# Folding the first expanding MLP into the linear attention's state, with text and image tokens in separate tiles

**Trace summary.** The page is one execution under the profiler, slowest core; times in us unless marked ns, Lnnn a source line. Parts: engine busy times, 40 slices in busy tenths (PEclk is TensorE's granted clock), DMA queues, the critical chain, the costliest instruction groups (busy, mean ns, idle before and its releaser), DMA issues. The chain is left out here.

```text
span 3062.8 us, 54181 instructions
## 1 busy us (share of the span) xinstructions
PE 2541.7 (83%) x14441; PEld 2012.6 (66%) x14442; DVE 1745.5 (57%) x4741; ACT 1119.4 (37%) x2283; POOL 912.7 (30%) x1109
## 2 busy tenths in 40 slices
PE   4996699958887887619999999985787766999996
PEld 2975599946776666507767676752676555777773
DVE  6785366635566666635555555549898653333335
ACT  2264233314444444313333333331675122333332
POOL 0043111133335555552222222220234561222220
PEclk6996799978888888759999999995898558999995
DMA  4973200059411111131111111115001311111104
GB/s 139 307 207 106 74 14 13 13 165 307 141 29 40 40 40 50 49 115 46 48 46 46 46 46 48 47 50 166 7 1 39 125 55 38 37 37 36 37 30 143
DMA packets 203196, 231.70 MB, mean 76 GB/s; under 512 B 18589, under 2 KB 186303, under 8 KB 202331
## 3 DMA queue, kind: packets, MB, share of 16 engines
q1 hardware_dynamic: 180540, 184.73, 20.9%
q0 software_dynamic: 21888, 44.97, 4.3%
q10 hardware_dynamic: 640, 0.39, 0.1%
HBM read 86.24 MB, written 143.36 MB: 75 GB/s over the span
## 5 line engine op out<-in xcount | busy, mean ns | idle before, releaser
L1369 PE MATMUL x0hps<-big,x0xT 96*128 (+1 forms) x1280 | 475.6, 493 | 0.0
L1340 POOL DMA_INDIRECT expert_out<-x0y,x0at x160 | 155.5, 972 | 492.8 <-issue 274.2
L1369 PEld LDWEIGHTS x0hps<-big,x0xT 96*128 96x128 f32 (+1 forms) x1280 | 218.8, 191 | 94.0 <-issue 2.0
L908 PE MATMUL d0y<-mlp_w,big 128*128 128x128 f32 x1296 | 240.3, 331 | 0.0
L1228 POOL TENSOR_TENSOR d0rs<-d0ss,half 128x12 f32<-128x12 f32 x72 | 164.6, 2285 | 239.3 <-DVE d0ss L1056 238.0
L1369 PE MATMUL x1hps<-w,x1xT 97*128 (+1 forms) x640 | 234.7, 489 | 0.0
L1064 DVE TENSOR_TENSOR d0z<-d0y,d0rs 128x768 f32<-128x768 f32 x108 | 103.4, 957 | 220.3 <-POOL d0rs L1228 219.1
L908 PEld LDWEIGHTS d0y<-mlp_w,big 128*128 128x128 f32 x1296 | 193.1, 224 | 44.6 <-issue 44.6
L1443 DVE TENSOR_SCALAR region<-x0hps 128x384 f32<-128x384 f32 x160 | 89.2, 557 | 202.5 <-PE x0hps L1369 202.5
L993 ACT ACTIVATE d0sq<-d0y 128x384 f32<-128x384 f32 x216 | 106.2, 492 | 241.0 <-PE d0y L908 238.4
L1389 PEld LDWEIGHTS x0yps<-w,big 128*128 128x128 f32 x960 | 164.4, 189 | 44.2 <-issue 1.8
(11 more groups left out here) (405 smaller groups left out, 5423.5 us busy)
## 6 DMA issues: line engine op xcount, KB each, us to landing
slot_rows<-empty SPq DMA_DIRECT2D x111, 772.0 KB, 10.3
x0xin<-slot_rows SPq DMA_DIRECT2D x160, 96.5 KB, 1.9
w<-in_w SPq DMA_DIRECT2D x3, 4608.0 KB, 13.6
ga0g<-expert_out SPq DMA_DIRECT2D x36, 384.0 KB, 3.6
big<-in_w SPq DMA_DIRECT2D x16, 576.0 KB, 4.3
x1xin<-slot_rows SPq DMA_DIRECT2D x80, 96.5 KB, 1.9
ga1g<-expert_out SPq DMA_DIRECT2D x36, 192.0 KB, 3.0
h<-h_in SPq DMA_DIRECT2D x1, 3456.0 KB, 9.6
```

Source lines behind the costliest of these rows:

```text
L908: mm = pe.matmul(y[:, q % 2, a, k * P:(k + 1) * P], src(i, 3 * a + k), m.mlp_w[:, mlps[n], :], start=False, stop=(k == 2))
L1340: pool.indirect_dma_start(out=m.ys, out_offset=bass.IndirectOffsetOnAxis(ap=at[:, s:s + 1], axis=0), in_=y[:, s % 2, :], in_offset=None).t ...
L1369: mm = pe.matmul(hps[:, s, half, 0:HW], xT[0:r, s, k, :], w1[0:r, e, k, half * HW:(half + 1) * HW], start=(k == 0), stop=(k == 1))
```

**Starting point.**

| | us |
|---|---|
| median of 3 runs | 3063.2 |
| the profiled execution's own time | 3064.61 |
| its span | 3062.8 |
| PE busy | 2541.7 (83%) |
| DVE busy | 1745.5 (57%) |
| ACT busy | 1119.4 (37%) |
| POOL busy | 912.7 (30%) |
| mean granted TensorE clock | 0.863 of full speed |

**Task.**

```python
q, k, v = heads(x @ Wq), heads(x @ Wk), heads(x @ Wv)      # 12 heads of 64
q, k = elu(q) + 1, elu(k) + 1
for i in range(3):                                         # pooling MLPs, 144 -> 72 -> 36 -> 18 rows
    kc = mlp(pairs_mean(kc), pool_W[i], ...); vc = pairs_mean(vc)
kc = kc / sqrt(18)
kv = einsum('bhnd,bhne->bhde', kc, vc)
out = (q @ kv) / (q . kc.sum(n) + 1e-6)
for i in (2, 1, 0):                                        # expanding MLPs, 64 x 64 for each head
    out = gelu(layernorm(out @ exp_W[i] + exp_b[i]) * g + be)
out = out @ Wo + bo
```

**Patch.** The first expanding MLP is linear up to its layer norm. Its weight is now multiplied into the value weight, and its centred bias is added to the pooled values (the column that sums the keys, for the denominators, goes into the state as a 65th column of each head). The layer norm behind it removes the denominator as a scale: the denominator's column is scaled with sqrt(64 eps), joins the squares, and plays the part of eps. `linear_attention` now ends in that MLP's norm and gelu, and `dispatch` runs two MLPs in place of three. Tiles are laid out as 4 groups of 9: eight tiles with the text of one sample each, and one with the image tokens of all eight. Queries are projected 256 wide, keys 512 wide. Image tiles take their product from eight states. `embed`, both layer norms, the quantised attention's output, the spectral part and the last store follow the new order, and `gather` no longer computes row statistics.

```diff
+GROUP = 9
@@ embed
-                for r in range(8):                       # 15 loads of text, 8 copies of image rows on ScalarE's queue
...
+                for g in range(4):
+                    sp.dma_start(h[:, GROUP * g:GROUP * g + 8, :],
+                                 ins["txt"][8 * g:8 * g + 8].rearrange("b n d -> n b d")).then_inc(h_text, 16)
...
-                    dve.tensor_tensor(emb[:, g, :], ps[:, g, 0:D], posb[:], ALU.add).then_inc(emb_done, 1)
+                    dve.tensor_tensor(h[:, GROUP * g + 8, :], ps[:, g, 0:D], posb[:], ALU.add).then_inc(emb_done, 1)
@@ keys
+        work = [(t, h) for t in range(NT // 4) for h in range(HP)]
...
+                        mm = pe.matmul(ps[:, n % 4, :], wk[:, k, h * P:(h + 1) * P], xT[0:DC, 4 * t:4 * t + 4, k, :],
+                                       start=(k == 0), stop=(k == 1))
@@ pooled_state
-                    dve.tensor_reduce(ksum[:, :, h], kcT[:, h, 0:TPOOL].rearrange("p (b n) -> p b n", n=NPOOL), ...
+                        mm = pe.matmul(vps[0:DC, k, h // 3, (h % 3) * P:(h % 3 + 1) * P], wvT[:, h, k * DC:(k + 1) * DC],
+                                       m.mlp_w[:, 5, :], start=True, stop=True)
...
+                pool.memset(vt[:, :, :, HD:], DEN_SCALE).then_inc(ones_ok, 1)
@@ linear_attention, TensorE
-                def denominators(b, s): ...
-                def numerators(b, s): ...
-                def spread(b, s): ...
+                def project(n, u):
...
+                            mm = pe.matmul(qps[:, at % 2, h * width:(h + 1) * width], wq[:, k, (2 * u + h) * P:(2 * u + h + 1) * P],
+                                           xT[0:DC, t[0]:t[-1] + 1, k, :], start=(k == 0), stop=(k == 1))
...
+                def state(b, a):
+                    if a == 0:
+                        pe.wait_ge(arrived[b % 2], 32 * (b // 2 + 1))
+                    if 2 * b + a >= 1:
+                        pe.wait_ge(kv_ok, 2 * b + a)
+                    for h in range(3 * a, 3 * a + 3):
+                        mm = pe.matmul(kvps[:, h % 3 * QW:(h % 3 + 1) * QW], kv_in[:, b % 2, h * P:(h + 1) * P],
+                                       kv_in[:, b % 2, A0 + h * QW:A0 + (h + 1) * QW], start=True, stop=True)
+                    mm.then_inc(kv_mm, 1)
+
+                def product(i, a):
+                    n, k = group_at[i]
+                    b = text_of(i)
+                    if a == 0:
+                        pe.wait_ge(q_ok, unit_at[n, 2] + 1)
+                        if b is not None:
+                            pe.wait_ge(kv_ok, 2 * b + 2)
+                        if i >= 2:
+                            pe.wait_ge(z_ok, i - 1)
+                    to = y[:, i % 2, a, 0:HALF]
+                    pe.matmul(to, m.ones3[:], m.tiny3[:].rearrange("p h e -> p (h e)"), start=True, stop=False)
+                    for h in range(3 * a, 3 * a + 3):
+                        cols = slice(h % 3 * QW, (h % 3 + 1) * QW)
+                        if b is not None:
+                            mm = pe.matmul(to[:, cols], q[:, slot_of[n], h, k * P:(k + 1) * P], kv_at(b)[:, h, :],
+                                           start=False, stop=(h % 3 == 2))
+                        else:
+                            for j in range(8):
+                                rows = slice(32 * (j // 2), 32 * (j // 2) + 32)
+                                mm = pe.matmul(to[rows, cols], qi[:, h, j // 2, j % 2, :], kv_at(8 * (i // GROUP) + j)[:, h, :],
+                                               start=False, stop=(h % 3 == 2 and j % 2 == 1), tile_position=(0, 32 * (j // 2)))
+                    mm.then_inc(u_mm, 1)
+
+                def turn(i, a):
...
+                for i in range(NT + 1):
+                    due = list(units.get(i + 1, [])) if i < NT else []
+                    b = text_of(i + 1) if i + 1 < NT else None
+                    for a in range(2):
+                        if i < NT:
+                            product(i, a)
+                    for a in range(2):
+                        if i >= 1:
+                            turn(i - 1, a)
+                        if b is not None:
+                            state(b, a)
+                        if due:
+                            project(*due.pop(0))
+                    while due:
+                        project(*due.pop(0))
@@ linear_attention, GpSimd
+                pool.memset(area_a, 0.0).then_inc(kv_zero, 1)
+                pool.memset(qi[:], 0.0).then_inc(qi_zero, 1)
+                for i in tiles:
+                    pool.wait_ge(ss_ok, i + 1)
...
+                    pool.tensor_tensor(rs[:, i % 2, :], ss[:, i % 2, :], m.half[:], ALU.pow).then_inc(rs_ok, 1)
@@ linear_attention, VectorE
+                for i in range(NT):
+                    b = text_of(i + 1) if i + 1 < NT else None
+                    if b is not None:
+                        diagonal(b, 0)
+                    total(i)
+                    if b is not None:
+                        diagonal(b, 1)
+                    for n, u in units.get(i + 1, []):
+                        elu(n, u)
+                    scale(i)
@@ gather
-                late = [add(k) for k in range(K // 2, K)] + ([stat_of] if stats is not None else [])
+                late = [add(k) for k in range(K // 2, K)]
@@ model
-                dispatch(m, "d0", lambda i, k: aT[:, i, k, :], (5, 4, 3), HP,
+                dispatch(m, "d0", lambda i, k: aT[:, i, k, :], (4, 3), HP,
```

More of the change, by code:

```diff
@@ L153, in _ @@
                 sp.dma_start(tok_b[:], ins["tok_b"]).then_inc(loaded, 16)
-                for r in range(8):
[L156 to L169, removed]
+                for g in range(4):
+                    sp.dma_start(h[:, GROUP * g:GROUP * g + 8, :],
+                                 ins["txt"][8 * g:8 * g + 8].rearrange("b n d -> n b d")).then_inc(h_text, 16)
+                sp.wait_ge(h_text, 64)
             @block.tensor
@@ L244, in compute @@
         link(dve.tensor_tensor(rest[:], braw[:], bmean[:].unsqueeze(2).to_broadcast([3, 6, HD]), ALU.subtract))
+        link(dve.tensor_scalar(trest[:, 0:HD], rest[:, 5, :], 1e-6, None, ALU.mult))
+        link(dve.memset(trest[:, HD:], 1e-6 * DEN_SCALE))
+        for k in range(3):
+            link(dve.tensor_copy(tpart[:, k], trest[:]))
+            link(dve.tensor_tensor(trest[:], trest[:], tpart[:, k], ALU.subtract))
+        link(dve.tensor_scalar(tsel[:], tpart[:, 0], m.ident[0:3, 0:1], None, ALU.mult))
+        for k in (1, 2):
+            link(dve.scalar_tensor_tensor(out=tsel[:], in0=tpart[:, k], scalar=m.ident[0:3, k:k + 1],
+                                          in1=tsel[:], op0=ALU.mult, op1=ALU.add))
+        for h in range(HP):
+            dve.tensor_copy(m.tiny3[:, h, :], tsel[:]).then_inc(done, 1)
         for k in range(3):
@@ L377, in _ @@
                 pe.wait_ge(loaded, 16)
[L379 to L383, removed]
+                for n, (t, h) in enumerate(work):
+                    if n >= 4:
+                        pe.wait_ge(k_ok, n - 3)
+                    for k in range(2):
+                        mm = pe.matmul(ps[:, n % 4, :], wk[:, k, h * P:(h + 1) * P], xT[0:DC, 4 * t:4 * t + 4, k, :],
+                                       start=(k == 0), stop=(k == 1))
+                    mm.then_inc(mm_ok, 1)
@@ L385, in _ @@
             @block.scalar
             def _(act):
[L387 to L392, removed]
+                for n in range(len(work)):
+                    act.wait_ge(mm_ok, n + 1)
+                    if n >= 4:
+                        act.wait_ge(k_ok, n - 3)
+                    act.activation(ex[:, n % 4, :], ps[:, n % 4, :], ACT.Exp).then_inc(exp_ok, 1)
@@ L394, in _ @@
             @block.vector
             def _(dve):
[L396 to L402, removed]
+                for n, (t, h) in enumerate(work):
+                    s = n % 4
+                    dve.wait_ge(exp_ok, n + 1)
+                    dve.tensor_scalar(ex[:, s, :], ex[:, s, :], 1.0, None, ALU.min).then_inc(min_ok, 1)
+                    dve.wait_ge(min_ok, n + 1)
+                    dve.scalar_tensor_tensor(out=kf[:, s, :], in0=ps[:, s, :], scalar=0.0, in1=ex[:, s, :],
@@ L407, in elu @@
                                       ALU.add).then_inc(kp_ok, 1)
-                pipelined(dve, B, 2, (0, elu))
-                dve.wait_ge(kp_ok, B)
+                dve.wait_ge(kp_ok, len(work))
 def fill(m, sp, layer, first, last):
@@ new lines, with tile_of, text_of, linear_attention @@
+QW = 2 * HD + 2
+HALF = HP // 2 * QW
+VROW = HP * QW
+def tile_of(b):
+    return GROUP * (b // 8) + b % 8
+def text_of(i):
+    return 8 * (i // GROUP) + i % GROUP if i % GROUP < 8 else None
+def linear_attention(m, xT, wq, big, aT):
+    tiles = list(range(NT))
+    groups = []
+    for i in tiles:
+        if i % GROUP < 8 and i % GROUP % 2:
+            groups[-1].append(i)
+        else:
+            groups.append([i])
```

(212 more changed lines are left out.)

279 lines of the change are left out of this document (87 added, 192 removed).

**Estimate beforehand.** The prediction took TensorE to bound attention and put dispatch at 11.7 us per tile, with TensorE about 9.3 us busy and VectorE 10.7 including one wait. Sum: 3063 - 155 + 50 - 14.5, about 2943 us, range 2890 to 3000.

**Effect.** Run time went up by 0.8%.

The changed kernel takes 3091.09 us in the median (3064.34 to 3099.78, 20 runs), beside 3063.59 us for the kernel before (20 runs): a ratio of 1.008, 95% interval 1.0064 to 1.0096. It became slower by 0.8%. The forecast was 2943 us. The profiled execution of the changed kernel took 3095.8 us. The granted clock, as a mean over an execution, was 0.815 to 0.829 of full speed in the changed kernel and 0.863 in the profiled execution of the kernel before.

What follows compares the result with a forecast made beforehand.

Steps and rivals of the forecast that it cites:

- Attention: plus 50 us forecast: Linear attention stage, taken as bounded by TensorE: 289 us of TensorE against 278, plus waits and clearing, about 50 us more.
- passes at the durations of the kernel before, 133 to 145 ns: Attention, text tiles: projection 2.65, product 2.0, state 1.6 and turning 0.85 us, priced at 133 to 145 ns per pass.
- a wait of 2 us into every second tile: Attention, text tiles: VectorE copies the state behind sum of squares and elu; square root, scale, gelu loop; 32 us added.
- the sentence on how the time might end slower: Strongest slower case: attention a 13 us latency chain at lower clock, plus 200; dispatch saves only 110; 3140 us, chance 0.03.
- The other half of that sentence: Dispatch in the slower case: it saves only 110 us because waits replace the removed work.
- the forecast's 0.11 to 0.12 us for one: Attention, image tiles: 96 narrow product passes estimated at 0.11 to 0.12 us each, so about 15.5 us a tile.
- Dispatch: minus 155 us forecast: Dispatch without its outer MLP: from 16.0 to 11.7 us per tile, 4.3 x 36 = 155 us saved.
- Small terms: minus 14.5 us forecast: Unused statistics minus 12.5, wider key projections minus 7, image rows in place minus 6, folded weight, split outputs, stores plus 11.
- 12.5 forecast: A stretch where VectorE is dense: 36 unused statistics of 0.347 us leave it, saving 12.5 us.

**Why the prediction was wrong.**

**Main cause.** The forecast was 2943 us, the measured time 3091. Dispatch, with an MLP less, gained what was expected and more; linear attention, which took that MLP over, grew by 211 us (293 to 504) and gave all of it back. The larger part of that growth is TensorE's clock: it had been granted 0.97 of full speed in the stage, and was granted 0.63. Of the 211 us, 150 are busy time of TensorE and 61 idle time. With useless products put into the time in which TensorE waits for the queries, and nothing else changed, the clock was 0.91, and the busy time for the same passes fell by 137 us (435 to 298, filler not counted). The stage took 391 us in place of 504, and the kernel 2988.66 us, 102 us less than the changed kernel, in spite of 61 us more of work on TensorE.

**Attention: plus 50 us forecast, plus 211 measured.** This is the step that failed. The forecast counted passes at the durations of the kernel before, 133 to 145 ns, which were measured at 2.4 GHz: a group of six passes over 130 columns takes 0.93 us at that level, and 1.67 us at 1.2 GHz. The forecast itself put a wait of 2 us into every second tile, for the copies of the states behind the sum of squares and elu, and added it as 32 us. The stops came, one ahead of nearly every pair of text tiles and four at image tiles, up to 3.4 us long, 51 us in all. But what ended them was the queries' elu, behind a gelu, a table load and the exponential on ScalarE; for copies of the states TensorE waited 2.6 us in the whole stage. And the forecast did not ask what such stops do to the clock. It left a lower clock to the sentence on how the time might end slower: a chain of 13 us a tile at a lower clock, plus 200 us, with a chance of 0.03. The lower clock came, at 14 us a tile (504/36), and the size was near. The chain alone was not the bound, as the stage lost 113 us with every pass of ScalarE and VectorE left as it was. The other half of that sentence, dispatch saving only 110 us, did not occur.

The Trainium skill ("TensorE: Matmul & The Clock Gate", Part 1, "What's actually happening") says that TensorE's default state is the throttled one and that activity releases the throttle. The traces agree in direction: the clock was 0.97 over a stage with TensorE nearly always busy, 0.63 with a stop a pair, and 0.91 with the stop filled.

**Missing from the sum: function tables.** The exponential of the queries and the gelu of the taken-over MLP now alternate on ScalarE. Each needs another table than the other, and 68 loads of 1.283 us appear in the stage, where there had been one. The forecast priced ScalarE's passes without them. One lies in the chain that ends each stop. With the exponential replaced by the gelu, so that the loads go and the queries are no longer elu plus one, the stage fell from 504 to 435 us and the kernel to 3028.11 us; with the stops filled as well, the stage took 364 us and the kernel 2952.47 us. So the loads are worth 27 us in the stage where the clock is held, and 69 us where it isn't. Without the filler's 55 us, the last stage would stand at 309 us by subtraction, an estimate, beside 293 before the change: the clock, the stops and the table loads leave little of the growth.

The Trainium skill ("ScalarE: Activation LUTs", "Table sets: the hidden batching unit") advises to batch activations by table set, and lists exp and gelu in different sets. The trace agrees: ScalarE loads at each turn from one to the other. The same page ("What ACT_TABLE_LOAD costs") states about 1283 ns for the load, which the trace shows too, and about 2.66 us for a whole switch with a drain. Here the measurement differs: the activation begins 0.01 us behind the load (415.40 + 1.28, then 416.69), and the load 0.02 us behind the activation ahead of it (414.71 + 0.67, then 415.40), so no drain shows.

**TensorE's own work.** A text tile was forecast at 7.1 us of TensorE and an image tile at 15.5, 289 us in all, against 278 before (8.6 us times 32 samples is 275, and the stage had 285 busy). With the stops filled and the clock at 0.91, TensorE's work without the filler was 298 us, close, but of two misses that offset each other. A group of six passes over 130 columns takes 0.93 us at 2.4 GHz, 0.155 us a pass; the 0.133 and 0.145 of the forecast come from groups of twelve. And the 96 narrow passes of an image tile take about 6 us even at 1.2 GHz, not 11: the forecast's 0.11 to 0.12 us for one was an estimate, and the trace has 0.059. So the fold did not relieve TensorE in this stage, where it was the bound: 285 us of work before, 298 after.

**Dispatch: minus 155 us forecast, minus 178 measured.** The mechanism was right. The kernel before with the MLP simply left out gains 182 us, in a dispatch stage of 551 us beside 549, so the gain does not depend on the rest of the change. Two things made it larger than forecast. Between 930 and 1250 us the changed kernel passes 28 tiles, 11.4 us each and not 11.7, which is 10 of the 23 us. The others fit the pipeline: an MLP takes two tiles of it, so it is two tiles shorter when it fills and drains. No run shows that part alone.

**Small terms: minus 14.5 us forecast, minus 2 measured.** The gather with the layer norm behind it, from which the row statistics were taken out, became 10 us shorter (12.5 forecast). The start, with the folded value weight in it, became 8 us shorter (13 forecast without that weight). The experts became 1 us shorter. Everything behind the gather cost 17 us: 2 in the quantised attention, 3 in the second dispatch, 5 in the second experts and the spectral part, 7 in the last gather, with its store. No run took these apart.

**What stays open.** The filled kernel's stage still takes 391 us, 98 more than before the change: 61 of that is the filler's busy time, 12 other work of TensorE and 25 idle time, of which the waits for the scaled product and for the gelu, ahead of the turning, are the largest (12.2 and 6.6 us). Whether another order of ScalarE and VectorE could remove the stop with no filler wasn't tried. The stop shown above leaves room for it: the queries' product was ready at 414.0 us, while ScalarE stood idle until 414.71 for the gelu that it takes first.

**What to carry to other kernels.**

Work moved into a stage in which TensorE was always busy has to be priced at both clocks. If the moved work makes TensorE wait in every turn, reckon the stage once with its passes at 2.4 GHz and once at 1.2 GHz, and not only the wait on top: here stops of 51 us in all came with 137 us more of busy time for the same passes. Look at which function tables the moved work needs before it shares a stage with other functions of ScalarE. To tell a clock loss from a chain, put useless products into the wait: here 61 us of added work made the kernel 102 us faster.

**What the runs showed of the hardware.**

In the attention stage of the changed kernel TensorE counts as busy for 86% (435.15 of 504 us), and the mean clock was 0.63; 137 of those busy microseconds were themselves the effect of the lower clock, as they went when it was 0.91. From 370 to 460 us, where the granted clock is 0.50 in every ten microseconds, PE was busy between 7.7 and 10.0 of ten, as in these two windows:

```profile
380.00:390.00 10.00, 7.73 (x24) 5.73 (x23) 4.20 (x8) 2.61 (x4) 2.27 (x1) 0.50 0.04 11
390.00:400.00 10.00, 10.00 (x34) 7.93 (x33) 1.69 (x3) 4.18 (x6) 2.27 (x1) 0.50 0.01 2
```

Products with 32 columns of weights, placed in four column groups of the array, overlap. In the groups of the stage, 288 of them last 0.382 us each in the mean, but fill only 14.9 us. In the changed kernel's timeline, 48 passes over 130 columns take 2.85 us, 0.059 us each, where six passes of the full width take 1.67 us, 0.278 each, both at 1.2 GHz (the bias pass ahead of either takes 0.50 us, against 0.33 at 2.4 GHz):

```profile
472.75 2.85 PE L759 MATMUL u_ps<-big,q_img 128*32 128x130 f32 x48
```

"TensorEngine Tiling (Array Packing)" of the Trainium skill ("Key Properties") says that tiles of the array can load weights and multiply in parallel. The row agrees, with a factor of 4.7 between the two; why it is above the four column groups is not taken apart.
